# Two feature tiles per expert pair, later attention outputs and a reordered last stage in a two-layer transformer kernel

## What was changed

Four things are done. In the expert stage, `K` and `Q` of a batch are spread over four steps with two tiles each instead of two steps with four; `V`, `KV`, `O`, `AT`, `Y1` and `norm2` are moved to fit, mostly by one step, and `norm3` by one step as well. Two things thereby leave the expert stage for the tail: `O` of batch 2 and the final scaling of batch 1. In the tail a normalisation is no longer one entry: `root` gives GpSimd's part and `scale` the VectorE part a place of their own, and the list is rearranged: `Y2` of batch 2 comes behind the whole gate computation of batch 3 (`advance 3, 40`), and the scalings of batches 2 and 3 come last. The bias of `qp` for batch 3 moves from VectorE to ScalarE. The counts of dummy matmuls ahead of `x2T`, `x3T` and `ghT` of batch 3 become 2, 8 and 8, and the tail's PSUM banks are assigned anew.

```diff
--- before.py
+++ after.py
@@ -33,7 +33,7 @@
 
 CW = 3
 EARLY_BASE = 2
-WARM = {("x2T", 3): 6, ("x3T", 3): 5, ("ghT", 3): 5}
+WARM = {("x2T", 3): 2, ("x3T", 3): 8, ("ghT", 3): 8}
 
 
 EARLY = dict(w_kq=4 * D, b_rope=4, cos=T, sin=T, w_v=D, ident=P, bv_row=D)
@@ -216,24 +216,26 @@
                                (13, "gate", 3, 0), (20, "combine", 3, 0)):
             beside[at].append((kind, b, i))
 
-        steps = ((0, "chunk", 0), (1, "norm1", 0), (3, "x2T", 0), (4, "kp", 0), (4, "qp", 0), (4, "V", 0), (5, "K", 0),
-                 (5, "K", 1), (5, "K", 2), (5, "K", 3), (6, "Q", 0), (6, "Q", 1), (6, "Q", 2), (6, "Q", 3), (7, "KV", 0),
-                 (8, "KT", 0), (8, "O", 0), (8, "O", 1), (9, "AT", 0), (10, "Y1", 0), (11, "norm2", 0),
-                 (13, "x3T", 0), (14, "lg", 0), (14, "la", 0), (16, "ghT", 0), (17, "Y2", 0), (17, "norm3", 0))
+        steps = ((0, "chunk", 0), (1, "norm1", 0), (3, "x2T", 0), (4, "kp", 0), (4, "qp", 0), (5, "K", 0),
+                 (5, "K", 1), (5, "V", 0), (6, "K", 2), (6, "K", 3), (7, "Q", 0), (7, "Q", 1), (7, "KV", 0), (8, "Q", 2),
+                 (8, "Q", 3), (8, "KT", 0), (9, "O", 0), (9, "O", 1), (10, "AT", 0), (11, "Y1", 0), (12, "norm2", 0),
+                 (13, "x3T", 0), (14, "lg", 0), (14, "la", 0), (16, "ghT", 0), (17, "Y2", 0), (18, "norm3", 0))
         for n in reversed(range(NB)):
             for at, kind, c in steps:
                 beside[PAIRS * (n + 1) + at].append((kind, n, c))
         del beside[NB * PAIRS:]
-        layer2 = [("chunk", 3, 0), ("flush", 3, 0), ("one", 3, 0), ("AT", 2, 0), ("Y1", 2, 0), ("norm1", 3, 0), ("x2T", 3, 0),
-                  ("kp", 3, 0), ("qp", 3, 0), ("V", 3, 0), ("norm2", 2, 0), ("K", 3, 0), ("K", 3, 2),
-                  ("one", 3, 1), ("Q", 3, 0), ("Q", 3, 2), ("KV", 3, 0), ("x3T", 2, 0), ("KT", 3, 0), ("lg", 2, 0),
-                  ("O", 3, 0), ("O", 3, 1), ("la", 2, 0), ("AT", 3, 0), ("advance", 2, 30), ("Y1", 3, 0), ("flush", 3, 1),
-                  ("base", 2, 0), ("norm2", 3, 0), ("ghT", 2, 0), ("x3T", 3, 0), ("Y2", 2, 0), ("lg", 3, 0), ("la", 3, 0),
-                  ("base", 3, 0), ("norm3", 2, 0), ("ghT", 3, 0), ("Y2", 3, 0), ("flush", 3, 2), ("norm3", 3, 0)]
-        tail_bank = {("AT", 2): 6, ("Y1", 2): 4, ("x2T", 3): 7, ("kp", 3): 6, ("qp", 3): 4, ("V", 3): 7,
-                     ("KV", 3): 2, ("x3T", 2): 3, ("KT", 3): 0, ("lg", 2): 1, ("la", 2): 2, ("O", 3): 4, ("ghT", 2): 3,
-                     ("AT", 3): 6, ("Y1", 3): 7, ("base", 2): 0, ("x3T", 3): 6, ("lg", 3): 4, ("la", 3): 5, ("base", 3): 1,
-                     ("ghT", 3): 3}
+        layer2 = [("chunk", 3, 0), ("root", 3, 1), ("flush", 3, 0), ("O", 2, 0), ("scale", 3, 1), ("flush", 3, 1), ("O", 2, 1),
+                  ("one", 3, 0), ("root", 1, 3), ("scale", 1, 3), ("x2T", 3, 0), ("AT", 2, 0), ("kp", 3, 0), ("Y1", 2, 0),
+                  ("flush", 2, 0), ("root", 2, 2), ("K", 3, 0), ("qp", 3, 0), ("K", 3, 2), ("V", 3, 0), ("one", 3, 1), ("Q", 3, 0),
+                  ("Q", 3, 2), ("KV", 3, 0), ("KT", 3, 0), ("scale", 2, 2), ("flush", 2, 1), ("O", 3, 0), ("O", 3, 1),
+                  ("x3T", 2, 0), ("AT", 3, 0), ("lg", 2, 0), ("Y1", 3, 0), ("root", 3, 2), ("flush", 3, 2), ("la", 2, 0),
+                  ("base", 2, 0), ("advance", 2, 4), ("scale", 3, 2), ("x3T", 3, 0), ("ghT", 2, 0), ("lg", 3, 0), ("la", 3, 0),
+                  ("base", 3, 0), ("advance", 3, 40), ("Y2", 2, 0), ("flush", 2, 2), ("root", 2, 3), ("ghT", 3, 0),
+                  ("Y2", 3, 0), ("flush", 3, 3), ("root", 3, 3), ("scale", 2, 3), ("scale", 3, 3)]
+        tail_bank = {("O", 2): 6, ("x2T", 3): 4, ("AT", 2): 5, ("kp", 3): 6, ("Y1", 2): 7, ("qp", 3): 4, ("V", 3): 5,
+                     ("KV", 3): 4, ("KT", 3): 5, ("O", 3): 0, ("x3T", 2): 4, ("lg", 2): 5, ("la", 2): 6, ("AT", 3): 7,
+                     ("Y1", 3): 2, ("ghT", 2): 3, ("x3T", 3): 4, ("base", 2): 5, ("lg", 3): 6, ("la", 3): 7, ("base", 3): 0,
+                     ("ghT", 3): 1}
         crowded = {s for one in beside for s in one}
 
         uses = [[] for _ in range(8)]
@@ -253,7 +255,7 @@
                 if (kind, b, c) not in crowded:
                     if kind == "one":
                         for i in range(4):
-                            uses[(2, 3, 0, 1, 4, 5, 6, 7)[4 * c + i]].append(("KQ"[c], b, i))
+                            uses[(2, 3, 0, 1, 6, 7, 2, 3)[4 * c + i]].append(("KQ"[c], b, i))
                     elif kind == "base":
                         uses[tail_bank[kind, b]].append(("Y2", b, 0))
                     elif kind not in ("K", "Q", "Y2") and (kind, b) in tail_bank:
@@ -477,6 +479,8 @@
                     rest_split(a, m)
                 if kind == "dev" or kind == "norm" and a == last:
                     deviation(0, a)
+                if kind == "root":
+                    deviation(m, a)
                 if kind == "norm1":
                     deviation(1, a)
                 if kind == "norm2":
@@ -607,7 +611,7 @@
                 if kind in ("K", "Q") and m % 2:
                     return
                 if kind in ("norm", "norm1", "norm2", "norm3", "chunk", "load", "split", "store", "late", "res", "maxq", "dev", "flush",
-                            "advance"):
+                            "advance", "root", "scale"):
                     return
                 u = (kind, b, m)
                 o = bank_of(u)
@@ -910,7 +914,7 @@
                     if a:
                         wait_full(act, ("K", a - 1, 3))
                     fn(kT, bank_of(u)[:, :], ACT.Identity, bias=c_["bk_col"]).then_inc(kT_done, 1)
-                if kind == "qp" and a != last:
+                if kind == "qp":
                     wait_full(act, u)
                     if a:
                         wait_full(act, ("Q", a - 1, 3))
@@ -1200,14 +1204,11 @@
 
                     finish(kind in ("combine", "ghT"))
                 if kind[:4] == "norm":
-                    first = a == last and kind != "norm"
-                    urgent.insert(0 if first else len(urgent), normalise(int(kind[4:] or 0), a))
+                    urgent.append(normalise(int(kind[4:] or 0), a))
+                if kind == "scale":
+                    urgent.append(normalise(m, a))
                 if kind == "gate":
                     routing.append(route(a))
-                if kind == "qp" and a == last:
-                    wait_full(dve, u)
-                    wait_full(dve, ("Q", a - 1, 3))
-                    V.tensor_scalar(qT, bank_of(u)[:, :], c_["bq_col"], None, ALU.add).then_inc(qT_done, 1)
                 if kind == "flush":
                     finish()
                 if kind == "advance":
```

## The program it belongs to

```python
def reference(x, ...):                       # x: [4, 512, 128] float32, four sequences ("batches")
    # layer 1: softmax attention (16 heads of 8, rotary), then 16 experts + shared expert
    x = _layernorm(x + _L0_attn_ref(x, ...))
    x = _layernorm(x + _L0_ffn_ref(x, ...))
    # layer 2
    x = _layernorm(x + _L1_attn_ref(x, ...))
    x = _layernorm(x + _L1_ffn_ref(x, ...))
    return x

def _L1_attn_ref(x, Wq, bq, Wk, bk, Wv, bv, Wo, bo, random_matrix):   # linear attention
    q, k, v = x @ Wq + bq, x @ Wk + bk, x @ Wv + bv                   # 16 heads of 8
    q_prime = (elu(q @ random_matrix) + 1) / 16                       # 32 features a head
    k_prime = (elu(k @ random_matrix) + 1) / 16
    kv = einsum('bhsm,bhsd->bhmd', k_prime, v);  k_sum = k_prime.sum(axis=2)
    out = einsum('bhsm,bhmd->bhsd', q_prime, kv) / max(q_prime . k_sum, 1e-6)
    return out @ Wo + bo

def _L1_ffn_ref(x, W, b, R, A, B):            # dense layer + 8 gated low-rank experts, top 2
    gate = top2_normalised(softmax(x @ R.T))
    gh = gate[..., None] * einsum('btd,erd->bter', x, A)
    return x @ W.T + b + einsum('bter,eor->bto', gh, B)
```

## The kernel as it stood

| what | before |
| --- | --- |
| median of 3 timed runs | 509.97 us (508.72 to 512.26) |
| profiled execution | 510.35 us, span 508.5 us |
| PE (matmul) busy | 456.9 us, 90% |
| DVE (VectorE) busy | 377.0 us, 74% |
| ACT (ScalarE) busy | 233.7 us, 46% |
| POOL (GpSimd) busy | 104.6 us, 21% |
| mean granted TensorE clock | 0.954 |

### Its profile

The page is one execution under the profiler, slowest core; times in us unless marked ns, Lnnn a source line. Parts: engine busy times, 40 slices in busy tenths (PEclk is TensorE's granted clock), DMA queues, the critical chain, the costliest instruction groups (busy, mean ns, idle before and its releaser), DMA issues. The chain is left out here.

```text
span 508.5 us, 8336 instructions
## 1 busy us (share of the span) xinstructions
PE 456.9 (90%) x3083; PEld 231.0 (45%) x3083; DVE 377.0 (74%) x1001; ACT 233.7 (46%) x323; POOL 104.6 (21%) x103
## 2 busy tenths in 40 slices
PE   8799989999999999998999899899889887987872
PEld 3332232333433343332445566456557555673761
DVE  6289897887889889879854988768756874754653
ACT  2404657667576665755684122632353234503310
POOL 9790073401571001000010002000200120012020
PEclk9979999999999999999999999989989997978896
DMA  5755342222232243310032213111301120000001
GB/s 153 241 149 187 95 123 102 95 72 68 49 119 95 71 116 106 109 29 1 23 85 43 83 62 104 42 43 43 82 23 43 41 84 1 1 21 1 2 0 41
DMA packets 24867, 36.19 MB, mean 71 GB/s; under 512 B 2678, under 2 KB 16246, under 8 KB 24822
## 3 DMA queue, kind: packets, MB, share of 16 engines
q1 hardware_dynamic: 24828, 35.67, 24.1%
HBM read 23.94 MB, written 11.53 MB: 70 GB/s over the span
## 5 line engine op out<-in xcount | busy, mean ns | idle before, releaser
L1156 DVE TENSOR_REDUCE negmax<-psum 128x1 f32<-128x512 f32 x256 | 170.2, 688 | 37.5 <-PE psum L541 37.4
L854 ACT ACTIVATE probs<-psum 128x1024 f32<-128x1024 f32 x128 | 127.6, 1022 | 60.0 <-PE psum L557 57.7
L541 PE MATMUL psum<-KS,QS 125*128 125x512 bf16 x256 | 100.1, 391 | 7.8 <-DVE negmax L1156 3.4
L576 PE MATMUL psum<-probs,VA 128*32 128x256 f32 x1024 | 80.5, 390 | 0.4 <-ACT probs L854 0.4
L557 PE MATMUL psum<-QS,KS 128*128 128x512 bf16 x256 | 76.0, 380 | 0.3
L833 PE MATMUL psum<-xT,late 128*128 128x512 f32 x144 | 72.1, 625 | 0.0
L465 POOL TENSOR_SCALAR var<-mv 128x4 f32<-128x4 f32 x16 | 3.6, 225 | 287.5 <-DVE mv L1063 287.4
L541 PEld LDWEIGHTS psum<-KS,QS 125*128 125x128 bf16 x256 | 24.9, 97 | 83.0 <-DVE negmax L1156 37.6
L986 ACT ACTIVATE QS<-psum 128x512 f32<-128x512 f32 x36 | 21.5, 598 | 60.3 <-PE psum L833 60.3
L820 PEld LDWEIGHTS psum<-late,QS 128*128 128x128 f32 x288 | 35.8, 192 | 18.5 <-DVE QS L1027 11.0
L820 PE MATMUL psum<-late,QS 128*128 128x128 f32 x288 | 39.7, 281 | 4.9 <-DVE QS L1027 3.1
(11 more groups left out here) (147 smaller groups left out, 552.5 us busy)
## 6 DMA issues: line engine op xcount, KB each, us to landing
stack_dram<-parts SPq DMA_DIRECT2D x24, 384.0 KB, 3.7
cw<-w_dram SPq DMA_DIRECT2D x32, 256.0 KB, 3.3
KS<-stack_dram SPq DMA_DIRECT2D x16, 288.0 KB
QS<-stack_dram SPq DMA_DIRECT2D x16, 288.0 KB
late<-in_late SPq DMA_DIRECT2D x6, 330.5 KB, 4.5
res<-in_x SPq DMA_DIRECT2D x4, 256.0 KB, 3.5
w_dram<-wT SPq DMA_DIRECT2D x4, 256.0 KB, 4.3
out_y<-KS SPq DMA_DIRECT2D x4, 256.0 KB, 2.3
```

Source lines behind the costliest of these rows:

```text
L541: mm(sm_bank(u)[:, :], QS[b % 2][0:KROW, h, qt * P:(qt + 1) * P], KS[b % 2][0:KROW, h, :], start=True, stop=True).then_inc(sm_full, 1)
L576: last_ = mm(ps[6][32 * j:32 * j + 32, q], VA[b % 2][:, kt, h, :], probs[:, n % 2, j, q], start=(kt == 0 and half == 0), stop=(kt == NT - ...
L854: fn(probs[:, n % 2, 2 * hf:2 * hf + 2, :], psum[:, 2 * hf:2 * hf + 2, :], ACT.Exp, scale=float(DH) ** -0.5).then_inc(exp_done, 1)
L1156: V.tensor_reduce(out=negmax[:, G % 4, i:i + 1], in_=sm_bank(u)[:, :], axis=X, op=ALU.max, negate=True).then_inc(sm_free, 1)
```

## Timing with the edit

The edit saved 4.7% of the run time.

The changed kernel takes 486.16 us (median of four runs, 485.14 to 488.64) against 510.99 us for the kernel before beside it. The ratio is 0.953, with a 95% interval of 0.947 to 0.958: about 24 us less, where 11 us were forecast, and outside the range given.

A forecast was written before the change was run, and what follows sets the result against it. The prediction took TensorE as the busiest engine, held up by waits around a batch's features and by batch 2's output. It summed 509.97 - 5 (features) - 4 (output) - 2 (end of tail) to about 499 us, range 491 to 507 us.

The forecast's parts named there:

- the features as the source of the stage's gain: Expert stage: two feature tiles a step let expert work cover evictions; 3 us for batch 2, about 1 us each for batches 0 and 1.
- half clock behind one wait: Batch 2's features: after TensorE idles 2.39 us for ScalarE, two expert matmuls take 3.48 us instead of 1.88 us.
- Batch 2's output in the tail: Output moved from ahead of the last down projection into TensorE's wait for the normalisation: up to 5.8 us, counted as 4.
- The path from the last down projection to batch 3's transpose: Start of the tail: 7.8 us before, about the same after, with two output evictions added on VectorE and other work dropped.
- The end of the tail: Batch 2's scaling no longer ahead of batch 3's gate, last projection perhaps faster, against longer dummy matmuls and close stores: net 2 us less.

## Looking back

### Why the prediction was wrong

**Cause of the outcome.** The kernel went from 510.99 to 486.16 us because TensorE now waits less beside the expert steps and spends less time at the low clock, and because batch 2's output no longer stands ahead of batch 3's chain. Split by the granted clock of every run, about 11 us of the gain are low clock (from 24 to 27 us a run to 14.5 us, counted as the span times what the mean clock lacks of full speed) and about 13 us all the rest. In the profiles the expert stage, from the first to the last tanh of its steps, fell from 167.4 to 153.3 us and the tail behind it from 68.6 to 61.5 us. Within the stage TensorE's idle time fell from 15.2 to 8.6 us and the low clock's cost from 6.9 to 1.7 us: together 11.7 of the 14.1 us. Another 1.1 us only moved behind the last tanh, with the last two Q tiles of batch 2. Of the 14.1 us, 9.1 us come without the spread of the features, from moving outputs, projections and normalisations by one step.

**The failed step: the features as the source of the stage's gain, 5 us.** The prediction gave the expert stage 5 us, all from spreading four feature tiles of a step over two, and put the other moves in the stage at nothing. The size for the spread was near, but only beside the other moves: put on top of them it brought 5.0 us in the stage (158.3 to 153.3 us), 3.9 us without what only moved, and 3.6 us by the timed runs, which is within their noise. Alone on the kernel before it took 513.85 us, no faster, since the last Q tiles then shared a step with the attention output, which waited 2.1 us in each of three batches and ran at a low clock.

**What it put at nothing: outputs, projections and normalisations one step later, for batches 0 and 1 too.** The prediction saw the later output only where it crosses into the tail, in batch 2. With the features left crowded and all else as in the changed kernel, 9.1 us of the stage's 14.1 us were still there (490.98 us), 4.8 us of them less idle time. The projections and the second normalisation alone one step later won nothing (511.92 us). With the outputs of batches 0 and 1 later as well it was 504.15 us, the stage 5.2 us shorter than before, 4.5 us of it less idle time; the low clock cost 23.5 us a run, little less than before. In the kernel before, these two outputs stood directly behind the transposed state that they read, waited only 0.6 us each and still ran at full clock (3.76 us against 3.66 us one step later for batch 1). So the outputs' own waits are a small part of it; moved together with the projections, they also take away waits of other steps, as the longest three ahead of down projections (1.8, 1.4 and 1.3 us, for VectorE).

**The clock.** The prediction saw half clock behind one wait (3.48 us against 1.88 us) and priced it at that place alone. In the kernel with only the spread, dummy matmuls, whose results nobody reads, were put into the 2.1 us waits ahead of the outputs. No output could start earlier, but the time fell from a ratio of 1.005 to 0.987, about 9 us, all of it low clock, and batch 0's output from 5.54 to 3.67 us: the clock cost about as much as the three waits (6.4 us), or more. Dummies in the three longest waits for ScalarE of the kernel before gave 506.12 us, with 6.6 us less low clock a run; in the profiled one the stage was no shorter (167.7 us), as batch 0's output became slow instead (5.10 us). Leaving out one of ScalarE's two passes over the features, with everything where it was, gave 506.14 us: 4.4 us less without the low clock's part, and the same low clock. So shorter waits and a higher clock are two gains, and one can come without the other; the change has both.

**Batch 2's output in the tail, forecast 4 us of at most 5.8 us.** Right in kind and, within the noise, in size: with that output alone put back, the kernel took 494.51 us, 6.4 us more by the ratios, with some 4 us either way. About 1.5 us of that belong to the spread features, beside which the output waits 2.14 us and not 0.62 us. The path from the last down projection to batch 3's transpose, forecast to stay at 7.8 us, fell to 5.95 us.

**The end of the tail, forecast 2 us.** The pieces came as forecast (last projection 1.16 us instead of 2.08 us, batch 2's scaling out of the way), but from batch 3's transpose to the end the profiled execution, the slowest of its four, shows 49.4 us, against 48.6 us before; a later kernel with the same tail took 47.5 us. So of the 2 us at most 1 us came: batch 3's output took 7.04 us at half clock (granted clock 0.50) behind two waits of 1.2 us. The new order alone, with the stage of before, took 510.82 us: by itself it wins nothing, but it gives batch 2's output its place. The dummy counts were no part of it: with the old ones the changed kernel took 485.32 us.

**Left open.** The bias moved to ScalarE was not tried alone, nor the outputs later without the projections, nor the last normalisation (`norm3`) of batch 1. Moving an entry also changes which of the three rotating PSUM banks the matmuls behind it take; no run separates that from its place. Of the 9.1 us, 3.9 us beyond the later projections and outputs of batches 0 and 1 are not divided further; `norm3` of batch 0, on the kernel with later projections, gave 2.2 us in the stage. Why a wait is followed by a low clock in one place and not in another was not settled. It is not the code alone: behind the same wait of 1.76 us, ahead of a gate of batch 1 (`lg`), three profiles show half clock for the next two expert matmuls (3.31 to 3.58 us), and a fourth, with the same code up to there, full clock (1.88 us).

### What to carry to other kernels

Price a wait of the busiest engine by what follows it as well: if the granted clock falls there, look for all waits in the stretch, since mending one can move the slow part to the next. Moves that each fill a hole which another leaves have to be tried together and apart; here the spread alone and the later projections alone gave nothing. Work that reads the result of a step's own last operation is worth trying one step later, and a matmul that waits for its PSUM bank is worth a try with the bank that was read longest ago (here that took a wait of 1.8 us away).

### What the runs showed of the hardware

A single wait of 2.14 us in an otherwise busy stretch was followed by the output at 5.54 us and two expert matmuls at 3.52 us; the same work took 3.67 and 1.96 us with dummies in the wait. The granted clock was 1.00 up to the wait, 0.66 on average in the output and 0.53 in the expert matmuls, and 1.00 throughout with the dummies; 1.00 and 0.50 are the two clock levels of 2.4 and 1.2 GHz. The Trainium skill, TensorE: Matmul & The Clock Gate, section "A second HAM failure mode: psum-queue depth-cycling", tells of a kernel in which TensorE idles briefly between groups of matmuls as PSUM banks cycle, and whose clock then swings between its levels; these runs agree that brief waits and a swinging clock go together, with the numbers above, though the wait ahead of the output is for VectorE's product and not for a bank.

Dummy matmuls also paid in the tail: ten of them in two waits of 1.2 us took batch 3's output from 7.04 to 4.13 us, and the kernel from a ratio of 0.953 to 0.942. The expert stage repeated to 0.1 us in the profiles of three kernels that have it unchanged (153.20 to 153.28 us), but a fourth took 151.6 us, with the same wait of 1.76 us and no half clock behind it. So a difference of about 2 us in the stage of single profiles can be the clock alone; the part ahead of the stage varied by 3 us.
